# Filler matmuls on TensorE in the gaps of the first load phase of a two-layer attention block

## The edit

GpSimd makes a second identity in the one-pass 32-bit type, `ident_r`, between two of its first memsets. TensorE multiplies it by itself 10 times after its 20 first transposes, 8 times after round 0 of the first head products, and 16 times after round 1. Those 16 use 64 rows of the array each, in turn the lower and the upper half, and write to two banks. Nothing reads what these 34 matmuls write. They wait for nothing but `ident_r`.

```diff
+        ident_r = sb("ident_r", [P, P], F32R)
@@ gpsimd
             nc.gpsimd.memset(minus_half[:], -0.5).then_inc(half_ready, 1)
+            pool.wait_ge(ident_ready, 1)
+            nc.gpsimd.tensor_copy(ident_r[:], ident[:]).then_inc(rounded, 1)
             nc.gpsimd.memset(craw, 0.0).then_inc(craw_zero, 1)
@@ tensor, head_products
                         if j == 3:
                             ins.then_inc(item_made, 1)
+                if (L, n, r) == (0, 0, 0):
+                    keep_busy(8)
+                if (L, n, r) == (0, 0, 1):
+                    keep_busy_by_halves(16)
+
+            def keep_busy(count):
+
+                for i in range(count):
+                    nc.tensor.matmul(ot_ps[:, 0:P], ident_r[:], ident_r[:], start=True, stop=True)
+
+            def keep_busy_by_halves(count):
+
+                for i in range(count):
+                    rows = slice(DH * (i % 2), DH * (i % 2) + DH)
+                    nc.tensor.matmul((ot_ps, tr_ps)[i % 2][:, 0:P], ident_r[rows, :], ident_r[rows, :], start=True, stop=True)
@@ tensor, start
             pe.wait_ge(ident_ready, 1)
             for i in range(WARM_UP):
                 nc.tensor.transpose(y_ps[:, 0:P], ident[:], ident[:])
+            pe.wait_ge(rounded, 1)
+            keep_busy(10)
             for S in STEPS:
```

More of the change, by code:

```diff
@@ L304, in block_kernel @@
         par_in, bo_in, wo_in, f2_in, out_done = sem("par_in"), sem("bo_in"), sem("wo_in"), sem("f2_in"), sem("out_done")
-        ident_zero, ident_ready, half_ready, craw_zero, table_call_ready = sem("ident_zero"), sem("ident_ready"), sem("half_ready"), sem("craw_zero"), sem("table_call_ready")
+        rounded, ident_zero, ident_ready, half_ready, craw_zero, table_call_ready = sem("rounded"), sem("ident_zero"), sem("ident_ready"), sem("half_ready"), sem("craw_zero"), sem("table_call_ready")
         item_made, item_hi_s, item_out = sem("item_made"), sem("item_hi_s"), sem("item_out")
```

## What the kernel has to compute

```python
def attn(xq, xc, Wq, Wk, Wv, Wo, bo):          # 16 heads of 64
    q, k, v = xq @ Wq, xc @ Wk, xc @ Wv
    p = softmax(q @ k.T * 64 ** -0.5)           # per head
    return (p @ v) @ Wo + bo
for each layer:
    x = attn(ln1(x), ln1(x), Wq1, Wk1, Wv1, Wo1, bo1) + x
    x = attn(ln2(x), context, Wq2, Wk2, Wv2, Wo2, bo2) + x
    h = ln3(x) @ Wff1 + bff1                    # 1024 wide, halves a and g
    x = (a * gelu(g)) @ Wff2 + bff2 + x
```

## Where the time went without the edit

| | us |
|---|---|
| time, median of 3 runs | 453.07 |
| lowest and highest of them | 452.85, 453.12 |
| span of the profiled execution, slowest core (core 4) | 450.0 |
| TensorE busy in it | 440.8 |
| spans of cores 0 to 7 | 449.9, 448.5, 448.5, 449.1, 450.0, 448.2, 449.9, 448.2 |
| mean granted clock of cores 0 and 4; of the others | 0.996; 1.000 |

### Profiler output for the unedited kernel

The page is one execution under the profiler, slowest core; times in us unless marked ns, Lnnn a source line. Parts: engine busy times, 40 slices in busy tenths (PEclk is TensorE's granted clock), DMA queues, the critical chain, the costliest instruction groups (busy, mean ns, idle before and its releaser), DMA issues.

```text
span 450.0 us, 10622 instructions; the slowest of 8 cores (448.2 to 450.0 us)
## 1 busy us (share of the span) xinstructions
PE 440.8 (98%) x3668; PEld 390.7 (87%) x3668; DVE 317.8 (71%) x780; ACT 332.5 (74%) x1343; POOL 170.7 (38%) x219
## 2 busy tenths in 40 slices
PE   5999999999999999999999999999999999999997
PEld 5888888888889988888989889888889899888887
DVE  3888677787677676855878677768776777576564
ACT  3697877888878877886368787787888788878822
POOL 2455554332335444431223445433423332534320
PEclk9899999999999999999999999999999999999999
DMA  8900000002001002000022000000100000000001
GB/s 207 289 8 0 2 2 1 0 3 95 1 10 39 2 1 96 1 1 2 1 82 84 1 2 1 1 1 2 48 1 2 1 2 2 0 2 1 0 3 48
DMA packets 4661, 11.81 MB, mean 26 GB/s; under 512 B 1344, under 2 KB 1856, under 8 KB 4608
## 3 DMA queue, kind: packets, MB, share of 16 engines
q1 hardware_dynamic: 4608, 11.13, 8.1%
HBM read 10.61 MB, written 0.52 MB: 25 GB/s over the span
## 4 chain that ended last, share of the span: by engine, by line
PE 93%; DVE 3%; DMA 2%; POOL 1%; issue 0%; SPq 0%; ACT 0%; DVEq 0%
PE ot_ps L635 14%; PE y_ps L653 12%; PE tr_ps L619 12%; PE it_ps L499 11%; PE it_ps L501 9%; PE it_ps L500 9%; PE sc_ps L499 7%; PE sc_ps L500 6%; PE sc_ps L501 6%; PE tr_ps L668 2%; PE ot_ps L668 2%; DMA x<-in_x 2%; PE it_ps L542 1%; PE it_ps L519 1%; DVE xn L872 1%; DVE w_lo L802 1%
## 5 line engine op out<-in xcount | busy, mean ns | idle before, releaser
L486 POOL TENSOR_TENSOR probs<-probs,rrec 128x308 f32<-128x308 f32 (+1 forms) x128 | 111.5, 871 | 217.7 <-DVE rrec L907 217.3
L755 ACT ACTIVATE probs<-sc_ps,nmax 128x128 f32<-128x128 f32 (+1 forms) x512 | 171.7, 359 | 4.1 <-DVE nmax L883 3.8
L755 ACT ACTIVATION_READ_ACCUMULATOR probs<-sc_ps,nmax 128x1 f32 x512 | 111.3, 217 | 0.0
L802 DVE TENSOR_TENSOR w_lo<-it_ps,w_hi 128x312 fp32r<-128x312 f32 (+1 forms) x128 | 74.5, 585 | 46.4 <-ACT w_hi L729 45.3
L729 ACT CAST w_hi<-it_ps 128x312 fp32r<-128x312 f32 (+1 forms) x128 | 65.3, 511 | 51.1 <-PE it_ps L501 49.8
L766 ACT COPY pt<-tr_ps 77x512 f32<-77x512 f32 (+1 forms) x128 | 75.9, 593 | 21.6 <-PE tr_ps L619 20.8
L883 DVE TENSOR_REDUCE nmax<-sc_ps 128x4 f32<-128x308 f32 (+1 forms) x128 | 73.6, 575 | 16.8 <-PE sc_ps L501 16.8
L619 PE MATMUL tr_ps<-ident,probs 128*128 128x128 f32 (+1 forms) x512 | 77.0, 272 | 0.0
L635 PE MATMUL ot_ps<-pt,v_sb 128*64 128x128 f32 (+1 forms) x1024 | 70.0, 279 | 0.0
L619 PEld LDWEIGHTS tr_ps<-ident,probs 128*128 128x128 f32 (+1 forms) x512 | 63.1, 143 | 6.4
L653 PE MATMUL y_ps<-wo_sb,ot 128*128 128x128 f32 x512 | 67.6, 275 | 0.0
(11 more groups left out here) (90 smaller groups left out, 688.1 us busy)
## 6 DMA issues: line engine op xcount, KB each, us to landing
raw<-in_wqk SPq DMA_DIRECT2D x4, 512.0 KB, 5.2
wo_sb<-in_wo SPq DMA_DIRECT2D x4, 512.0 KB, 8.3
raw<-in_wqk SPq DMA_DIRECT2D x4, 448.0 KB, 8.6
hid<-in_wv SPq DMA_DIRECT2D x2, 512.0 KB, 6.1
raw<-in_w SPq DMA_DIRECT2D x2, 512.0 KB, 3.5
hid<-in_wv SPq DMA_DIRECT2D x2, 384.0 KB, 7.1
f_sb<-in_w SPq DMA_DIRECT2D x1, 512.0 KB, 13.6
bo_bc<-in_bo SPq DMA_DIRECT2D x1, 384.0 KB, 12.5
```

The costliest lines, as they stand in the source:

```text
L486: nc.gpsimd.tensor_tensor(pr, pr, rrec[:, k % PRING, :].unsqueeze(2).to_broadcast([P, HG, J]), ALU.mult).then_inc(probs_normed, 1)
L755: ins = nc.scalar.activation(probs[:, k % PRING, t, 0:ph.J], sc_ps[k % 2][:, t * ph.JP:t * ph.JP + ph.J], ACT.Exp, bias=nmax[:, k % PRING, ...
L802: nc.vector.tensor_tensor(w_lo[:, w_slot(g), cols], src[:, 0:ph.HI * ph.GJ], w_hi[:, w_slot(g), cols].bitcast(F32), ALU.subtract).then_inc ...
```

## Forecast, written ahead of the run

Loads bound the start until about 12 us, then TensorE is busy nearly throughout, so a start delay reaches the end. 453.07 us less 0.3 us for the clock, with fillers absorbed by gaps, gave 452.8 us, range 452.1 to 454.2.

## Measured

Run time stayed within half a per cent, down by 0.21%.

The kernel with the fillers took 452.07 us (median of 17 runs), the kernel before 453.12 us (median of 17). The ratio of the undisturbed executions is 0.9979, with a 95% interval of 0.9970 to 0.9988: about 1.0 us, or 0.2%, faster.

What follows compares the result with a forecast made beforehand.

Steps and rivals of the forecast that it cites:

- What the change gives: At the start on TensorE: fillers can give back only the granted clock, which fell to 0.50 (1.2 GHz) on core 4.
- The size: First w items: a fall costs at most 0.9 us on one core; 0.1 us won in that execution, 0.3 over several.
- The price of the fillers: TensorE's early gaps: some 0.06 us per 128-column filler; ten 0.6 us, eight 0.5, sixteen at most 1.0, mostly absorbed by gaps.
- The rival: TensorE's start: 128-column fillers cost 0.23 us each, first w item about 3 us later, 456.0 us; chance of slower 0.21.
- the 1.2 us gap before the first w items: TensorE's second gap, 1.23 us waiting for VectorE's a_lo: core 4's clock fell to 0.50 here; sixteen fillers would fit.

## Review

### Why the prediction was right in direction and three times too small

**What the change gives: the clock, as forecast.** The prediction said that the fillers can only win back the fall of TensorE's clock from 2.4 to 1.2 GHz in the first w items. That is the main cause of the measured 1.0 us. In 52 undisturbed executions of the kernel before, on two chips, 123 of 416 records of a core show such a fall, and in 46 of the 52 the slowest core was one that fell. With the 34 fillers none of 96 records fell on one of these chips, and the mean slowest span there went from 450.73 to 449.71 us; in the first measurement one of 128 fell, and its core was the slowest of its execution, at 452.5 us. With GpSimd's copy and TensorE's wait alone, no fillers, 25 of 96 fell and the time stayed (ratio 1.0006, interval 0.9993 to 1.0019), so it is not the shift of the first instructions.

**The size: this step failed.** The prediction priced a fall at 0.9 us, from two cores of one execution. Paired like that, the price holds: two cores that began the same work 0.2 us apart ended 1.2 us apart. But it then reasoned that a late core at full clock, at 449.9 us beside a fallen one at 450.0 us, leaves 0.1 us to win, and took 0.3 us for the average. Two things were wrong in that. The profiled execution had only short falls: 0.996 in the mean, where 31 of the 123 falls are at 0.992 and their cores end at 450.95 us in the mean, against 450.00 us for the short ones and 448.66 us for cores at full clock. And the metric is the slowest of eight cores, so a fall on 30 in 100 records touches nearly every execution. What was to be won can be estimated: take each fall off its core's span, 0.95 us for a short one (the paired price) and 1.9 us for a long one (their cores end another 0.95 us later). The mean slowest span of the kernel before then goes from 450.73 to 449.7 us on the chip where the whole change took 449.71 us, and from 450.39 to 449.5 us on the other. That is 0.9 to 1.0 us, not 0.3. The measured 452.07 us stands at the very low end of the predicted range, 452.1 to 454.2 us.

**The price of the fillers: this step failed too, and it cost next to nothing.** The prediction took 0.06 us for a filler, half of the 0.12 us at which matmuls of 256 columns start. At full clock they start 0.11 us apart. With 64 columns instead of 128 they still start 0.11 us apart, so the time of one is not that of its columns; what stays the same is the load of its 128 columns of weights. That the load sets it was not tested with fewer columns of weights. The Trainium skill, "TensorE: Matmul & The Clock Gate", section "LDWEIGHTS (loading the stationary operand)", has the load take the number of weight columns divided by 1.2 in ns, here 107 ns, whatever the number of rows. The spacing of 0.11 us at full clock agrees with it, for 128 and for 64 rows in pairs; the spacing at 1.2 GHz, where the fillers of 64 columns start 0.21 us apart on a slow core, does not. By the spacing the 34 fillers are some 2.9 us of TensorE at full clock (26 times 0.11, the sixteen counting as eight pairs) and not 2.1. They took more where the clock was not up when they began: on one core of the changed kernel's profile the first ten alone took 1.86 us, and all 34 some 3.9 us. The gaps of the late cores hold that. On the early ones it does not fit: a core whose first w item had started at 10.48 us, after 1.39 us of idle time, now started it at 11.95 us with none, behind the fillers. Cores at full clock end 0.48 us later than before in the mean (449.20 against 448.72 us), of which some 0.4 us are delay: the rest is that late cores had fallen and so were missing from the kernel before's records at full clock. The slowest core hardly pays it: with the whole change the mean slowest span is 449.71 us, and the estimate for the kernel before without its falls, and without any filler, was 449.7 us.

**The rival.** The case for a slower kernel was that a narrow one-pass matmul costs as much as a full float32 transpose, 0.23 us, and 456 us result. Its premise came true and its price did not. The 0.23 us had been read from the first 20 transposes, of which most or all run at 1.2 GHz though the recorded clock is 1.00: they start 0.21 us apart there and 0.11 us apart once the clock is up. A filler costs the same as such a transpose at either clock, 0.21 or 0.11 us, and most of them ran at the higher one.

**Which fillers do it.** Taken alone, the 18 before the second round of head products leave 2 of 96 records fallen (ratio 0.9988, interval 0.9977 to 0.9998), and the 16 behind it leave 5 of 88 (0.9996, 0.9983 to 1.0008). Either group takes away most of the falls; so both gaps count, and the 1.2 us gap before the first w items, in which the prediction had the clock fall, is not it alone. Which group does more is not shown, as the intervals overlap. The last falls are costly, since each one makes its core the slowest. Without the first ten, one of 96 records shows a fall, yet 5 of 12 executions were 3 to 4 us slow, with one core at 453.0 to 453.5 us at a recorded clock of 1.000 in most. Why is not settled: no trace of that variant shows such an execution. A trace of the fillers with 64 columns shows two cores of that kind, at 1.2 GHz by the spacing of their matmuls until about 21 us while the record says 1.00. Two facts pull apart. In the three traces of kernels with the ten at full width, the first head products took 1.16 us on all 24 cores, while in the four traces of kernels without the ten they took 1.24 to 2.08 us on 8 of 32 cores: there the clock came up late. But all eight were at full speed when their first w items began (11.3 to 12.0 us), and without any fillers no record at full clock exceeds 450.5 us (293 records of the kernel before). So the missing ten alone do not make the slow kind; it was seen only with the other fillers in place or with narrow ones, and its cause stays open.

### What to carry to other kernels

Where a metric is the slowest of several cores, price a chance event by how often any core has it, and look at the spans and clocks of many executions: the one in the profile need not stand for them. Fillers that hold the clock pay when the gaps hold them; price one by the measured spacing of the same form (0.11 us here for 128 columns of weights, whether 64 or 128 are streamed), and not by its columns, and expect early cores to pay. Read the clock also from the spacing of equal matmuls, before a price is taken from them.

### What the runs showed of the hardware that was not expected

- The granted clock in the records can be 1.00 while the array runs at half speed: matmuls of 256 columns started 0.21 us apart on a core until 21 us, and 0.12 us after, with 1.00 recorded in every window of that stretch; the span was 455.3 us against 449.8 us of a core of the same execution. The Trainium skill, "TensorE: Matmul & The Clock Gate", section "Seeing it yourself", says that the trace's clock events have been "observed to be unreliable"; this case agrees.
- On every core of all eight traces the first float32 transposes start 0.21 us apart while 1.00 is recorded, and those after the rise 0.11 us apart; the rise came at another time on each core.
- At full clock a one-pass 32-bit matmul with 128 columns of weights started no faster than every 0.11 us, with 64 or 128 columns streamed, and two of 64 rows each in different halves of the array shared one such interval.
